# An attention and feed-forward layer on eight cores: float32r parts without scales, one stream of weight pairs, and the folded matrix computed late

**Profile.** The page is one execution under the profiler, slowest core; times in us unless marked ns, Lnnn a source line. Parts: engine busy times, 40 slices in busy tenths (PEclk is TensorE's granted clock), DMA queues, the critical chain, the costliest instruction groups (busy, mean ns, idle before and its releaser), DMA issues.

```text
span 304.3 us, 5416 instructions; the slowest of 8 cores (295.6 to 304.3 us)
## 1 busy us (share of the span) xinstructions
PE 275.1 (90%) x2241; PEld 140.8 (46%) x2241; DVE 226.5 (74%) x389; ACT 151.3 (50%) x202; POOL 96.5 (32%) x60
## 2 busy tenths in 40 slices
PE   5799988995999996998599999999989998898994
PEld 1367443642464443543264346345534643454551
DVE  1369779954996799639986995799595959897533
ACT  1123718374684377343945935666384767430210
POOL 4310005322382047200860544073226321402700
PEclk9999999999699997999889999999999999999999
DMA  4999791384414600491019202910500020000004
GB/s 98 271 277 302 249 281 30 51 171 143 130 48 161 169 23 1 43 310 48 0 16 273 110 2 39 354 43 0 168 26 2 0 54 0 2 2 0 0 2 138
DMA packets 8648, 30.73 MB, mean 101 GB/s; under 512 B 2672, under 2 KB 3120, under 8 KB 6576
## 3 DMA queue, kind: packets, MB, share of 16 engines
q1 hardware_dynamic: 7920, 29.98, 34.7%
q10 hardware_dynamic: 576, 0.33, 0.4%
q0 software_dynamic: 128, 0.07, 0.1%
HBM read 29.30 MB, written 1.08 MB: 100 GB/s over the span
## 4 chain that ended last, share of the span: by engine, by line
PE 49%; DVE 33%; DMA 12%; ACT 3%; issue 2%; SPq 0%; DVEq 0%
PE pP L1064 15%; PE pD L1116 12%; DMA WN<-weights 8%; PE pD L1121 6%; DVE gmax L565 5%; PE pP L1049 4%; DVE QHL L645 4%; DVE AHL L645 3%; DMA FQ<-q_ffn 3%; PE pA L990 2%; DVE S L684 2%; PE pD L990 2%; DVE wsc L635 2%; DMA group_rows<-gmax 2%; DVE turn_in L565 2%
## 5 line engine op out<-in xcount | busy, mean ns | idle before, releaser
L358 POOL TENSOR_TENSOR WS<-WN,WS 128x1024 f16<-128x1024 f32 x37 | 82.2, 2229 | 162.4 <-ACT WN L397 162.3
L1064 PE MATMUL pP<-CHL,WS 128*128 128x512 f16 x480 | 107.5, 379 | 4.4 <-DVE QHL L645 4.0
L1064 PEld LDWEIGHTS pP<-CHL,WS 128*128 128x128 f16 x480 | 45.6, 98 | 59.8 <-issue 8.2
L1116 PE MATMUL pD<-AHL,WS 128*128 128x512 f16 x208 | 53.4, 404 | 5.7 <-DVE X L666 5.7
L394 ACT ACTIVATE WS<-WN,wts 128x1024 f16<-128x1024 f32 x40 | 45.4, 1137 | 23.7 <-DVE wts L638 16.3
L565 DVE TENSOR_REDUCE gmax<-WN 128x1 f32<-128x1024 f32 x34 | 40.9, 1209 | 8.8 <-DMA WN<-weights 8.7
L397 ACT ACTIVATE WN<-WN,wts 128x1024 f32<-128x1024 f32 x37 | 42.0, 1134 | 0.0
L1116 PEld LDWEIGHTS pD<-AHL,WS 128*128 128x128 f16 x208 | 20.6, 102 | 32.9 <-issue 12.3
L409 ACT ACTIVATE QHL<-pP 128x512 f16<-128x512 f32 x32 | 19.0, 595 | 30.2 <-PE pP L1064 30.0
L645 DVE SCALAR_TENSOR_TENSOR QHL<-pP,QHL 128x512 f16<-128x512 f32 x32 | 21.9, 686 | 13.8 <-ACT QHL L409 13.6
L1121 PE MATMUL pD<-AHL,WS 128*128 128x512 f16 x104 | 27.6, 389 | 4.3 <-DVE AHL L645 4.3
(11 more groups left out here) (172 smaller groups left out, 325.9 us busy)
## 6 DMA issues: line engine op xcount, KB each, us to landing
WN<-weights SPq DMA_DIRECT2D x7, 1536.0 KB, 11.1
WN<-weights SPq DMA_DIRECT2D x8, 1024.0 KB, 12.0
gall<-group_rows SPq DMA_DIRECT2D x8, 384.0 KB, 5.9
WN<-weights SPq DMA_DIRECT2D x3, 512.0 KB, 9.1
FQ<-q_ffn SPq DMA_DIRECT2D x4, 256.0 KB, 8.5
XN<-x_rows SPq DMA_DIRECT2D x2, 512.0 KB, 9.9
X<-x_cols SPq DMA_DIRECT2D x1, 1024.0 KB, 11.2
FB<-w_base SPq DMA_DIRECT2D x3, 256.0 KB, 8.8
```

The costliest lines, as they stand in the source:

```text
L358: pool.tensor_tensor(pair16(i, k, 1), pair32(i, k), pair16(i, k, 0), ALU.subtract).then_inc(low_of_pair(i, k)[0], 1)
L1064: last = mm(pP[t % 2][:, :], WS[i % 2][:, t, w, c, :], CHL[:, h, c, :], start=(c == 0 and w + h == 0), stop=(c == NC - 1 and w == 1))
L1116: mm(pDense(i, c)[:, tokens], WS[i % 2][:, DT + c, w, g, :], attention(i)[:, 0, g, tokens], start=(j == 0 and g == 0 and w == 0), stop=False)
```

**Starting point.**

| what | value |
|---|---|
| timed executions, median of 3 (lowest to highest) | 306.47 us (306.31 to 308.42) |
| span of the profiled execution, slowest core (core 7) | 304.3 us |
| spans of the 8 cores in it | 295.6 to 304.3 us |
| TensorE matmul busy | 275.1 us, 90% |
| VectorE busy | 226.5 us, 74% |
| ScalarE busy | 151.3 us, 50% |
| GpSimd busy | 96.5 us, 32% |
| mean granted TensorE clock, core 7 | 0.977 |
| chain that ended last, by engine | TensorE 49%, VectorE 33%, DMA 12%, ScalarE 3% |

**Reference program.**

```python
c = einsum('bct,bcd->bdt', x, W_cond[condition])          # 32 x 32 matrix per sequence, chosen of 16
qkv = c @ w_qkv.T                                         # 32 query heads, 8 key/value heads of 128
scores = einsum('bskgd,btkd->bkgst', q, k) / sqrt(128)    # causal, sequences of 32
x = x + (softmax(scores) @ v) @ w_dense.T
base  = x @ W.T
low   = x @ lora_A[label]                                 # rank 32, chosen of 5 (labels 0 to 2 occur)
delta = low @ lora_B.T * 0.5
w_ffn = scale * (qweight - zero_point)
x = x + (base + delta) @ w_ffn.T + bias
```

**Patch.** All split operands but those inside the attention (Q, K, V, probabilities) become float32r, a 32-bit type. They need no scale, so the maxima of tokens, dense weights, folded matrix and residual go, with the broadcasts through DRAM, and ScalarE makes one pass over a weight pair and not two. Only the projections to Q, K and V are still scaled into fp16, by a bound from one small matmul. All weight tiles, those of the fold too, come as one stream of 46 pairs through a ring of 5 raw and 6 split pairs. Values are made for four heads at once (512 columns wide), at heads 0 and 3. The fold comes after the last head's scores, with three split products in float32r. The 32 x 32 matrices are chosen by a product with a one-hot row and a sum on chip, where an indirect DMA gathered them.

```diff
-        WN = [sb(f"WN{m}", [P, WT, E]) for m in range(2)]
-        WS = [sb(f"WS{m}", [P, WT, 2, NC, P], f16) for m in range(2)]
+        RAW = sb("RAW", [P, 2 * RAWS, E])
+        WH = sb("WH", [P, 2 * RING, E], f32r)
+        WL = sb("WL", [P, 2 * RING, E], f32r)
+        CHL = sb("CHL", [P, 2, NC, TOK], f32r)
...
+        AHL = sb("AHL", [P, 2, G, TOK], f32r)
...
             def weight_high(i, k):
...
-                act.activation(pair16(i, k, 0), pair32(i, k), ACT.Copy, scale=pair_scale(i, k)
-                               ).then_inc(high_of_pair(i, k)[0], 1)
-                if i > 0 or k >= QKV_PAIRS:
-                    act.activation(pair32(i, k), pair32(i, k), ACT.Copy, scale=pair_scale(i, k)
+                act.activation(pair_part(WH, q), pair_raw(q), ACT.Copy).then_inc(s["w_hi"], 1)
...
+            for q in range(st.pairs):
+                pool.wait_ge(s["w_hi"], q + 1)
+                pool.tensor_tensor(pair_part(WL, q), pair_raw(q), pair_part(WH, q).bitcast(f32), ALU.subtract
+                                   ).then_inc(s["w_lo"], 1)
...
+            def choose(n):
+                if n % 2 == 0:
+                    dve.tensor_tensor(chosen[0], wcond[:, :, :], onecond[:, n, :].unsqueeze(2).to_broadcast([P, NCOND, S]),
+                                      ALU.mult).then_inc(s["chosen_dve"], 1)
+                    dve.wait_ge(s["chosen_dve"], n // 2 + 1)
+                else:
+                    dve.wait_ge(s["chosen_pool"], n // 2 + 1)
+                dve.tensor_reduce(gath[:, n, :], chosen[n % 2].rearrange("p n d -> p d n"), AX.X, ALU.add
+                                  ).then_inc(s["gath_ready"], 1)
+                dve.wait_ge(s["gath_ready"], n + 1)
+                dve.tensor_tensor(bd[:, n, :, :], gath[:, n, :].unsqueeze(1).to_broadcast([P, TB, S]),
+                                  diag[:, :].unsqueeze(2).to_broadcast([P, TB, S]), ALU.mult).then_inc(s["bd_ready"], 1)
...
+            def bound(kind, i):
...
+                mm(pT[:, 0:last - first], xmat[:, :], wmax[:, first:last], start=True, stop=True
+                   ).then_inc(s["bound_done"], 1)
...
+            def values(b, n):
+                tiles_split(("v", b, HALF - 1))
+                bank_free(number("v", b, n))
+                at = st.slot(("v", b, 0))
+                for c in range(NC):
+                    for h, w in HL:
+                        last = mm(pP[number("v", b, n) % 2][:, :], CHL[:, h, c, n * P:(n + 1) * P],
+                                  (WH, WL)[w][:, at:at + HALF, c * P:(c + 1) * P],
+                                  start=(c == 0 and h + w == 0), stop=(c == NC - 1 and h == 1))
                 last.then_inc(s["p_done"], 1)
...
+            def fold(ic):
+                key = ("fold", 0, ic)
+                tiles_split(("rank", 0, 0) if ic == NC else ("ffn", 0, NC - 1))
+                bank_free(number(*key))
+                for mc in range(NC):
+                    left, c = (("rank", 0, 0), mc) if ic == NC else (("base", 0, mc), ic)
+                    for w, h in HL:
+                        last = mm(pP[number(*key) % 2][:, :], piece(w, left, c), (WH, WL)[h][:, st.slot(("ffn", 0, mc)), :],
+                                  start=(mc == 0 and w + h == 0), stop=(mc == NC - 1 and w == 1))
+                last.then_inc(s["p_done"], 1)
...
             end = KV - 1
-            dense(end - 1, 0, [0])
-            scores(end)
-            dense(end - 1, 0, [1])
-            dense(end - 1, 1)
-            dense(end - 1, 2)
-            dense(end - 1, 3, [0])
+            fold(0)
+            fold(1)
             attend(end)
-            dense(end - 1, 3, [1])
+            for n in range(2, NC + 1):
+                fold(n)
             for c in range(NC):
                 dense(end, c)
```

More of the change, by code:

```diff
@@ L24, with __init__, _tile, _product @@
 P = 128
+class Stream:
+    def __init__(self, KV, G, NC, NT, ring, raw):
+        self.KV, self.NC, self.NT, self.ring, self.raw = KV, NC, NT, ring, raw
+        self.PROJ = G + 1
+        self.V_STAGE = KV // 2 - 1
+        self.tile, self.product = {}, {}
+        self.used_by = {}
+        for i in range(KV):
+            for t in range(self.PROJ):
+                self._tile("qk", i, t)
+                self._product("qk", i, t)
+                self.used_by[self.tile["qk", i, t]] = ("p", self.product["qk", i, t])
+            if i > 0:
+                for c in range(NC):
+                    self._tile("d", i - 1, c)
+                    self.used_by[self.tile["d", i - 1, c]] = ("d", (i - 1) * NC + c)
+            if i in (0, self.V_STAGE):
+                batch = int(i > 0)
+                for v in range(KV // 2):
+                    self._tile("v", batch, v)
+                for n in range(NT):
+                    self._product("v", batch, n)
+                for v in range(KV // 2):
+                    self.used_by[self.tile["v", batch, v]] = ("p", self.product["v", batch, NT - 1])
+        assert len(self.tile) % 2 == 0
+        self.fold_pair = len(self.tile) // 2
+        for name in ("base", "ffn"):
+            for c in range(NC):
+                self._tile(name, 0, c)
+        self._tile("rank", 0, 0)
+        for c in range(NC + 1):
+            self._product("fold", 0, c)
+        for name in ("base", "ffn"):
+            for c in range(NC):
+                self.used_by[self.tile[name, 0, c]] = ("p", self.product["fold", 0, NC])
+        self.used_by[self.tile["rank", 0, 0]] = ("p", self.product["fold", 0, NC])
+        for c in range(NC):
+            self._tile("d", KV - 1, c)
+            self.used_by[self.tile["d", KV - 1, c]] = ("d", (KV - 1) * NC + c)
+        self.tiles = len(self.tile)
+        self.pairs = (self.tiles + 1) // 2
+        v = [self.slot(("v", b, 0)) for b in range(2)]
+        assert all(x + KV // 2 <= 2 * ring for x in v)
+        self.maxed = sorted({t // 2 for (kind, _, _), t in self.tile.items() if kind in ("qk", "v")})
+    def _tile(self, *key):
+        self.tile[key] = len(self.tile)
+    def _product(self, *key):
+        self.product[key] = len(self.product)
+    def slot(self, key):
+        return self.tile[key] % (2 * self.ring)
+    def pair(self, key):
+        return self.tile[key] // 2
+    def width(self, q):
+        return min(2, self.tiles - 2 * q)
+    def pairs_of(self, keys):
+        found = sorted({self.pair(k) for k in keys})
+        return found[0], found[-1] + 1
+    def freed_by(self, what):
+        out = []
+        for q in range(self.pairs - self.ring):
+            last = max((self.used_by[t] for t in (2 * q, 2 * q + 1)), key=self.order)
+            if last == what:
+                out.append(q + self.ring)
+        return out
+    def order(self, what):
+        kind, n = what
+        if kind == "p":
+            i = [k for k, v in self.product.items() if v == n][0]
+            if i[0] == "fold":
+                return (self.KV, 0, n)
+            if i[0] == "v":
+                return (0 if i[1] == 0 else self.V_STAGE, 2, n)
+            return (i[1], 0, n)
+        stage = n // self.NC + 1
+        return (stage, 1, n)
@@ L121, in build_program @@
         fsc = sb("fsc", [P, 2])
+        MHL = sb("MHL", [P, 2, NC, E], f32r)
+        LA = sb("LA", [P, NC, NLAB * R])
+        LAHL = sb("LAHL", [P, NC, 2, NLAB * R], f32r)
+        BST = sb("BST", [P, E], f32r)
+        LOWM = sb("LOWM", [P, NT, 2, NLAB, R])
+        LOWF = sb("LOWF", [P, NT, R])
+        LOWS = sb("LOWS", [P, NT, NJ, R])
+        LOWT = sb("LOWT", [P, TOK], f32r)
         mask = sb("mask", [P, S])
         ident = sb("ident", [P, P])
[L125 to L140, removed]
-        ones = sb("ones", [P, P])
-        xsc = sb("xsc", [P, 12])
+        ones = sb("ones", [P, P])
+        xmax = sb("xmax", [P, 1])
+        xmat = sb("xmat", [P, P])
+        wmax = sb("wmax", [P, st.pairs])
+        qsc = [sb(f"qsc{j}", [P, 5]) for j in range(KV)]
+        vsc = [sb(f"vsc{j}", [P, 5]) for j in range(2)]
         pP = [pb(f"pP{m}") for m in range(2)]
@@ L216, in attention, with pair_raw, pair_part @@
[L216 to L226, removed]
+        def pair_raw(q):
+            at = 2 * (q % RAWS)
+            return RAW[:, at:at + st.width(q), :]
+        def pair_part(buffer, q):
+            at = 2 * (q % RING)
+            return buffer[:, at:at + st.width(q), :]
@@ new lines, in piece, with number, maxima_until, head_pairs @@
+        def piece(h, key, c):
+            return (WH, WL)[h][:, st.slot(key), c * P:(c + 1) * P]
+        def number(*key):
+            return product_of[key]
+        def maxima_until(q):
+            return len([m for m in st.maxed if m <= q])
+        def head_pairs(i):
+            return st.pairs_of([("qk", i, t) for t in range(PROJ)])
+        def value_pairs(b):
+            return st.pairs_of([("v", b, v) for v in range(HALF)])
+        bounds = []
+        for i in range(KV):
+            bounds.append(("qk", i))
+            if i == 0:
+                bounds.append(("v", 0))
```

(266 more changed lines are left out.)

940 lines of the change are left out of this document (241 added, 699 removed).

**Predicted.** The prediction took TensorE, busy for 90% of the span, to bound the kernel. Start -8, float32 fold -7, late fold +9 and waits -5 summed to -11 us, so 295 us, range 284 to 308.

**Outcome.** Run time went up by 2.0%.

The changed kernel takes 314.12 us (median of four executions; 313.02, 313.68 and 314.56 in three of them) against 307.42 us of the kernel before on the same chip: ratio 1.0199, 95% interval 1.0137 to 1.026. Timed again on another chip it gave 1.0206 (1.0144 to 1.0269). It is 2% slower where 4% less was forecast. They are compared with the changed kernel on its own two chips (313.0 to 315.6 us) and not with the kernel before.

A forecast was written before the change was run, and what follows sets the result against it.

The forecast's parts named there:

- Float32r was taken as one pass at 215 ns: TensorE's 512-column matmuls: float32r assumed one pass at 215 ns, so projections, dense tiles and values cost what they did before.
- The rival that the prediction named: TensorE: float32r weight loads not hidden, some 1,070 matmuls at 240 ns, adding 27 us, 322 us; slower overall given 0.16.
- The start was to gain 8 us: Kernel start: values begin at 26.97 us before; main work was to begin at about 19 us, gaining 8 us.
- the four choices: Start: after the first load at 8.9 us, four choices of about 1.7 us, mixing and one split lead to about 19 us.
- not a third as the prediction has it: Start of the kernel before: values begin at 26.97 us, after a third of the fold, the gather and the token scales.
- 7 us of float32 fold were to go: Main part: two pieces of float32 fold still inside it, 3.4 us each, go, saving 7 us.
- the late fold to add 12.9: Late fold on TensorE: adds 60 matmuls at 215 ns, 12.9 us, of which some 4 us fill a wait.
- 4 would fill the wait for the last softmax: Late fold: some 4 us of its 12.9 us fill TensorE's wait for the last softmax.
- The waits were to give 5 us less: TensorE's waits for VectorE and ScalarE, about 18 us after 45 us, were expected to fall by some 5 us.
- The tail was to be about even: Kernel's tail: loses the residual's scale but gains a longer low-rank chain, about even.
- the residual's scale as a gain: Tail: the residual's scale goes, counted as offsetting the longer low-rank chain; no separate size given.
- the longer low-rank chain: Tail: the low-rank chain gets longer, counted as about even with losing the residual's scale; no separate size given.

**Why the prediction was wrong.**

The measured outcome is 2% slower (314.1 against 307.4 us). The main cause is that a float32r matmul of 512 columns, with its own weight load, follows the one before at 226.7 ns instead of the 215.8 ns of fp16. There are 1,072 of them, which makes 11.7 us on an engine that is busy for 92% of the span. With nothing but the type of these tiles put back to fp16, the changed kernel took 302.7 us where the unedited one took 314.4 to 315.6 us on the same chip, and was 2% faster than the kernel before (309.2 us there).

Point by point:

- **Float32r was taken as one pass at 215 ns, as an assumption that no row showed.** This step failed. One pass is right; the distance isn't: it is 226.7 ns. The assumption had been argued from plain float32, which came every 430 ns at 512 columns, two passes of 215 ns, 3 ns over the 426.7 ns of its columns at 2.4 GHz. With the projections cut into halves of 256 columns, each half took 119.8 ns, so at 256 and 512 columns the extra is a fixed 13 ns per instruction over the columns, against 2.5 ns in fp16 at 512. The rival that the prediction named, weight loads that are not hidden, at 240 ns each and +27 us, had the right sign at more than twice the size (+11 ns, +11.7 us); its mechanism was not shown. The Trainium skill, "TensorE: Matmul & The Clock Gate", section "Wait — 56ns, not 53.3ns?", gives N / 2.4 GHz + about 2.5 ns for the distance of warm matmuls, from which 215.8 ns is the estimate for 512 columns. The fp16 matmuls of these traces have just that; the float32r ones don't. The same page of the Trainium skill, section "Weight-path perf modes — Fast Weight Load (FWL) and DoubleRow", says that the fast load is on only when the input is not FP32 and was measured at about twice the speed. The loads here are recorded at 192 ns in float32r and 98 ns in fp16. That the slower load is what makes the 13 ns was not separated by a run, since each matmul brings its own load.
- **The start was to gain 8 us.** 3.9 us came: the first projection began at 23.1 and not at 19 us. The copies of the small matrices landed only at 11.1 us and not at 8.9, and the four choices, with the splits between them, ran from 11.2 to 20.5 us on VectorE; the 1.7 us each that the forecast had for them stood in no row, and the sum alone takes 1.0 us. Then TensorE waited 3.2 us for the maxima of tokens and weights that the first bound needs, and ran 24 matmuls in 8.30 instead of 5.44 us at the 1.2 GHz level that it had fallen to. Together the start cost 2.2 us instead of giving 8. (By the first value of the kernel before, 24 of the 40 float32 matmul records of its fold were done, not a third as the prediction has it; no term rests on that.)
- **7 us of float32 fold were to go, and the late fold to add 12.9, of which 4 would fill the wait for the last softmax.** The sizes were right: the two pieces were 3.44 us each, and the late fold took 5.44 + 8.43 = 13.9 us, 12.9 of them at the fp16 distance. The filling wasn't: with the fold cut down to five matmuls TensorE waited only 1.0 us for the softmax, because the dense tiles of the head before cover most of it. What the fold does cover is the time in which VectorE splits the last attention output: with the fold cut down, 3.2 us of waits and a granted clock of 0.66 appeared there, and the time fell by only some 5 us for 12.5 us of matmuls left out.
- **The waits were to give 5 us less.** The direction was right and the size far too small. Between the first projection or value and the first product with the folded matrix, TensorE's waits fell from 18.2 us to 6.0, of which 3.2 are those of the start told above. The waits for split parts and free banks are nearly all gone; which of the changes removed them (fewer maxima on VectorE, no broadcasts, no second pass on ScalarE) was not tested one by one. The clock fell less often too: from 45 to 185 us it was granted at 0.93 to 0.97 before, and here at 1.00 but for 0.95 between 115 and 150 us. Both together are about 18 us, a remainder and not a reading: the stretch grew by 5.3 us, though 11.1 of spacing, 6.1 of fold and 6.1 of the late start were added. It is why the kernel lost only 2%.
- **The tail was to be about even.** From the first product with the folded matrix to the end it grew by 5.5 us, 25.2 against 19.7 us. The forecast counted the residual's scale as a gain, but that had overlapped the dense tiles (TensorE waited 0.8 us for it), and took the longer low-rank chain as its equal. On TensorE the tail grew by 2.2 us of waits for that chain (the sum over twice the elements, 2.49 against 1.26 us, and the split behind the turning), 0.8 us of turning in float32 (1.17 against 0.40), 1.9 us of half clock behind these waits, and some 1.2 us of float32r distance at wide and narrow matmuls; some 0.6 us came back behind its last matmul.

Against the forecast of -11 us the terms moved by +11.1 (spacing between the first projection and the first product with the folded matrix; the rest is in the tail), +10.2 (start), +4.1 (fold), +5.5 (tail) and -13 us (waits and clock): +17.9, which is the span's +6.9 us. Without the first, the kernel would still have been faster, as the run with fp16 tiles shows.

**What to carry to other kernels.**

When a tuned kernel keeps TensorE 90% busy, a new operand type is first of all a question of the distance between two matmuls; measure it at the widths used before any saving on the other engines is counted, since eleven nanoseconds at a thousand matmuls took back 11.7 us of the some 15 us of waits that the change had removed. A wider matmul pays a fixed cost less often, so float32r wants its full 512 columns. And work moved to the end fills only the waits that are really there: 12.5 us of late fold hid 4.2 us of waits, most of them not behind the softmax as forecast. Look at who ends them in the trace.

**What was not expected of the hardware.**

- Float32r at 512 columns: 226.7 ns; at 256 columns: 119.8 ns; fp16 at 512: 215.8 ns. Over its columns at 2.4 GHz float32r pays 13 ns per instruction at either width, and nothing per column. With 320 and 160 columns in turn it pays more, 257 ns a pair against 205 in fp16.
- Plain float32 came every 430 ns at 512 columns, two passes of 215 ns with one load, with no such extra, though its loads are recorded as long as those of float32r (190 to 224 ns); the float32 rows could not have shown it.
- Removing matmuls can lower the clock: with the late fold cut down to five matmuls, TensorE waited 4.2 us, the granted clock was 0.66 from 265 to 275 us (1.00 with the fold), and the 48 matmuls that follow took 13.20 instead of 10.88 us.
